# The shared expert's products moved from the start to the end of each batch (attention with a graph network, and a mixture of experts)

## The chip, the cores and the metric

One core of one Trainium2 chip runs the whole kernel. The metric is the device time of one execution in microseconds (us). Engines are called by their names in the profile: PE (TensorE; PEld is its weight load), DVE (VectorE), ACT (ScalarE), POOL (GpSimd) and SP (SyncE, which issues most DMAs).

## What is computed

Eight batches of 256 tokens with 128 features each. `out = x + attention(xn) + ffn(xn)`, with `xn = layernorm(x)`. The reference, cut to what matters:

```python
# attention: 16 heads of 64, then two rounds of a graph network over adj
attn = softmax(mask(q @ k.T));  out = attn @ v
adj = clip(attn + eye, 0, 1);   deg = adj.sum(-1)
for l in range(2):              # feats starts as v
    h = adj @ (feats @ gnn_w[l] + gnn_b[l]) / deg
    feats = gelu(h + feats)
out = out + feats @ lin_w + lin_b
result = layer_norm(out @ Wo, gamma_out)
# ffn: one shared expert and 2 of 8 routed experts per token
shared = silu(xf @ Ws1) * (xf @ Ws3) @ Ws2
h = silu(xf @ We1[e]) * (xf @ We3[e])
routed = sum over the two chosen e of w[e] * (h @ We2[e])
ffn = (shared + routed) / 3
```

## The kernel before

Every engine runs one instruction stream, written out by hand, and the streams meet at semaphores. The work is a sequence of eight batches of four kinds: "first" (which also routes all tokens of all batches to experts), "second" (POOL scatters the tokens into blocks by expert with indirect DMAs, L623), five "mid" (each also computes eight blocks of 128 routed tokens) and "last" (POOL gathers the routed results with indirect DMAs, L630, and DVE combines them). In each batch 16 heads go by in eight steps `s` of two heads. The later stages are in halves of eight heads.

The order on PE is the list that `product_jobs(kind)` makes. A step holds the transposes of the exponentials (`turn`, L1434), scores of the next pair (L1505, L1508), values (`vh`, L1367 to L1369), queries and keys (`qk`), the blocks' products in a mid batch (`bturn`, `bup` L1396, `bdown` L1401), and layer one (`layer1`, L1438 to L1440). After the steps come layer two of half one (`layer2` 0 and 1, L1462 and L1464), its weighing (`weigh2` 0 and 1, L1470), layer two and weighing of half two (`layer2` 2 and 3, `weigh2` 2 and 3), and the output product (`stack`, `out`). PE takes each product in this order and waits for its inputs.

The products' results rotate through eight PSUM banks. The slot of a job in the list gives its bank, and `free_bank` (in the PE stream) makes a product wait until the reader of the job eight slots earlier is done: `READ_BY` names that reader's semaphore. So a job put in or taken out shifts which reader a later product waits for.

The shared expert is these pieces, once a batch:
- PE `gate_up` and `up`: twelve matmuls of 256 columns (L1446, which calls `split_product` at L1367 to L1369), in step 0.
- ACT `tanh` (L772) and DVE `hidden` (L1129 and L1133, each 128x512 with one operand in PSUM), in step 0. `hidden` also frees the banks of `gate_up` and `up`.
- PE `down`: eight matmuls (L1453), in step 2.
- DVE `add_down` (L1155), in step 3, which adds x and writes `ffn`. A small `memset` behind it gives `x_taken`, and SP may then load the next x (`next_x`).

The end of a batch, which the change touches, runs like this. DVE: `norms` and `scale_layer1` of half two (L1011 to L1022), then the routing's `choose_second` in the first batch (L1074 to L1086) or a block's copy and hidden values in a mid batch (L1148, L1139, L1142), `scale_weigh2` (L1177, twice), `sum_layer2` of half one (L1184), the split of the next batch's turned x, `scale_weigh2` twice and `sum_layer2` of half two (L1184). ACT: `gelu1` of half one (L797), the copies of layer one, `norm_xa`, the copies `copy_z` of layer two, `gelu1` of half two, `gelu2` (L811). POOL: four `tensor_tensor` for each half, L674 (`bias_f1`), L685, L687 and L690 (`weigh_values`), 128x1024 each, back to back. At a batch's start POOL finishes the previous batch's result (`finish`: L612, L615, L618); in the last batch the gather stands behind it.

SP in a mid batch: four blocks loaded, the last result stored, `next_x`, then four more loads with the stores between them.

Of the kernel before, what the change touches and what calls it, by code (L numbers as in the profile page):

```python
# [56 lines left out]
def product_jobs(kind):  # L57

    jobs = []
    mid, first, more = kind == "mid", kind == "first", kind != "last"  # L60
    two = lambda what, n: [(what, 2 * n), (what, 2 * n + 1)]
    for s in range(PAIRS):
        if s == 1:
            jobs.append(("vh", s))
        if s >= 1:
            jobs += two("turn", s - 1)
        if s + 1 < PAIRS:
            jobs += two("scores", s + 1)
        if s == 0 and not first:
            jobs.append(("out_turn", 0))  # L70
        if s != 1:
            jobs.append(("vh", s))
        if s + 2 < PAIRS:
            jobs.append(("qk", s + 2))
        if mid and s >= 1:
            jobs.append(("bturn", s - 1))
        if s == 0:
            jobs += [("gate_up", 0), ("up", 0)]
        if mid and s >= 2:
            jobs.append(("bup", s - 2))  # L80
        if s >= 1:
            jobs += two("layer1", s - 1)
        if s == 2:
            jobs.append(("down", 0))
        if mid and s >= 3:
            jobs.append(("bdown", s - 3))
        if first and 2 <= s <= 5:
            jobs.append(("rturn", s - 2))
        if first and s in (4, 6):
            jobs.append(("rgates", s // 2 - 2))  # L90
    jobs += two("turn", PAIRS - 1)
    if mid:
        jobs += [("bturn", 7), ("bup", 6)]
    jobs += two("layer1", PAIRS - 1)
    if mid:
        jobs.append(("bdown", 5))
    jobs += two("layer2", 0)
    if mid:
        jobs.append(("bup", 7))
    jobs += two("weigh2", 0)  # L100
    if first:
        jobs.append(("rrank", 0))
    if mid:
        jobs.append(("bdown", 6))
    jobs += two("layer2", 1)
    if more:
        jobs.append(("x_turn", 0))
    if mid:
        jobs.append(("bdown", 7))
    jobs += two("weigh2", 1)  # L110

    stack = lambda p: ("stack", p)
    part = lambda p: ("out", p)
    jobs += [("skip", n) for n in range(-(len(jobs) - 1) % BANKS)]
    jobs.append(stack(0))
    if more:
        jobs.append(("qk", PAIRS))
    jobs.append(stack(1))
    if more:
        jobs.append(("qk", PAIRS + 1))  # L120
    jobs += [stack(2), part(0), stack(3), part(1)]
    if more:
        jobs += two("scores", PAIRS)
    jobs += [stack(4), part(2), stack(5), part(3), stack(6), part(4), stack(7), part(5), part(6), part(7)]
    return jobs
# [77 lines left out]
def build(nc, x, gamma_in, Wq, Wk, Wv, gnn_w, gnn_b, lin_w, lin_b, Wo, gamma_out,  # L203
# [6 lines left out]
    with ExitStack() as ctx:  # L210
# [176 lines left out]
        def _(sp):  # L387
# [27 lines left out]
            def next_x(b, n):  # L415
                need(sp, b, "x_taken", 1)
                sp.dma_start(x_in[:], x_dram[n]).then_inc(once["x_loaded"], 16)
# [18 lines left out]
            def store_block(b, n):  # L436
                need(sp, b, "by_copied", n + 1)
                sp.dma_start(ys_rows[b.r * PER_MID + n], yb[:, n % BUFS]).then_inc(once[f"ys{n % BUFS}"], 16)
# [5 lines left out]
            for r in range(MIDS):  # L444
                b = It("mid", r)
                for n in range(BUFS):
                    load_block(b, n)
                leave_result(b, r + 1, r * 16 + 32)
                next_x(b, r + 3)
                for n in range(BUFS):  # L450
                    load_block(b, BUFS + n)
                    store_block(b, n)
                for n in range(BUFS, PER_MID):
                    store_block(b, n)
            last = It("last", None)
            leave_result(last, B - 2, 16 * (B - 1))
            need(sp, last, "bdown", 0)
# [250 lines left out]
        def _(act):  # L708
# [20 lines left out]
            def read(b, kind, n):  # L729

                need(act, b, kind, n + 1)
                return bank(kind, n, b.kind)
# [29 lines left out]
            def copy_l1(b, h):  # L762
                src = read(b, "layer1", h)
                if h == 0:
                    act.wait_ge(once["o_w_split"], 1)
                nc.scalar.copy(l1[:, h, :, :], src[:, 0:T * VHW].rearrange("p (t d) -> p t d", t=T)
                               ).then_inc(sem["layer1_copied"], 1)

            def tanh(b):
                src = read(b, "gate_up", 0)  # L770
                need(act, b, "down", 0)
                nc.scalar.activation(hid[:], src, ACT.Tanh, scale=0.5).then_inc(sem["tanh_done"], 1)  # L772
# [56 lines left out]
            def batch(b):  # L829
# [5 lines left out]
                for s in range(PAIRS):  # L835
                    if s == 1:
                        copy_vh(b, s)
                    if s >= 1:
                        copy_et(b, 2 * s - 2)
                        copy_et(b, 2 * s - 1)  # L840
                    if s != 1:
                        copy_vh(b, s)
                    if s + 2 < PAIRS:
                        copy_qk(b, s + 2)
                    if s + 1 < PAIRS:
                        exps(b, 2 * s + 2)
                    if mid and s >= 1:
                        copy_bx(b, s - 1)
                    if s == 0:
                        tanh(b)  # L850
                    if mid and s >= 2:
                        block_tanh(b, s - 2)
                    if s + 1 < PAIRS:
                        exps(b, 2 * s + 3)
                    if s >= 1:
                        copy_l1(b, 2 * s - 2)
                        copy_l1(b, 2 * s - 1)
                    if first and 2 <= s <= 5:
                        copy_rx(b, s - 2)
                    if first and s in (4, 6):  # L860
                        exp_gates(b, s // 2 - 2)
# [5 lines left out]
                gelu1(b, 0)  # L867
                copy_l1(b, H - 2)
                copy_l1(b, H - 1)
                if more:  # L870
                    norm_xa(b)
                copy_z(b, 0)
# [24 lines left out]
            for r in range(MIDS):  # L897
                batch(It("mid", r))
# [4 lines left out]
        def _(dve):  # L903
# [309 lines left out]
            def batch(b):  # L1213
# [4 lines left out]
                for s in range(PAIRS):  # L1218
                    if s >= 1:
                        set_diagonal(b, s)  # L1220
                    if s == 3:
                        add_down(b)
                    if mid and s >= 4:
                        copy_by(b, s - 4)
                    if s + 1 < PAIRS:
# [8 lines left out]
                        split_qk(b, s + 2)  # L1234
                    if s == 0 and not first:
                        finish_norm(b)
                    if s == 0:
                        hidden(b)
                    if mid and s >= 2:
                        block_hidden(b, s - 2)  # L1240
                    if first and s == 0:
# [25 lines left out]
                    block_hidden(b, 6)  # L1267
                norms(b, 1, link)
                scale_layer1(b, 1, link)
                if first:  # L1270
                    choose_second(b, link)
                if mid:
# [4 lines left out]
                if first:  # L1277
                    copy_ranks(b)
                sum_layer2(b, 0)
                if mid:  # L1280
                    copy_by(b, 6)
                if more:
# [296 lines left out]
```

## Time and profile before

| | us |
|---|---|
| median of 3 runs | 686.45 (684.45 to 686.58) |
| the profiled execution | 688.92 |
| its span, first to last instruction | 686.8 |
| busy PE, DVE, ACT, POOL | 557.8, 489.9, 435.9, 303.1 |
| mean granted TensorE clock | 0.944 of 2.4 GHz |

The busy times are shares of the whole span. No engine is busy all the time, and the stages have different limits, so the time of a change must be read from the stage in which it acts. In the rows of a timeline the two numbers at the front are the start and the duration in us, and a bracket at the end says how long the engine was idle before and which instruction released it. A name such as L1184 is a line of the kernel.

### The profile page before, as it was taken

What the parts mean: (1) busy time and instruction counts of PE and PEld (TensorE: products, weight loads), DVE (VectorE), ACT (ScalarE), POOL (GpSimd) and SP (SyncE); (2) the same over time, 40 slices, a digit from 0 to 9 for tenths busy, and PEclk for the clock granted to TensorE, in tenths of its full rate; (3) what the DMA queues carried; (4) which work ended last, traced back from release to release, by engine and by line L of the source; (5) the groups of instructions that cost most, each with busy time, mean ns of one, the idle gap of its engine ahead of it and who ended that gap; (6) DMA issues with size and microseconds to landing.
All of it is one profiled execution on the core that took longest, in us unless ns stands there. A gap on an engine that the chain in (4) does not pass through costs nothing.

```text
span 686.8 us, 13935 instructions
## 1 busy us (share of the span) xinstructions
PE 557.8 (81%) x4591; PEld 501.4 (73%) x4591; DVE 489.9 (71%) x1521; ACT 435.9 (63%) x1250; POOL 303.1 (44%) x205
## 2 busy tenths in 40 slices
PE   4689569880889978999789987999789997996373
PEld 3578458770688977899688986899688986885262
DVE  4598997742777678766877679766877679646565
ACT  4578437781369855788459864687459875696141
POOL 4624741477932066111911057111821148277871
PEclk9899979996899999999999999999999999999697
DMA  8300000111031312113030312213040220043001
GB/s 238 143 9 1 1 0 2 43 51 32 0 94 46 94 34 86 44 41 96 9 112 16 89 41 69 59 40 93 9 116 9 74 63 12 14 108 80 17 1 31
DMA packets 48389, 36.37 MB, mean 53 GB/s; under 512 B 5952, under 2 KB 46016, under 8 KB 48064
## 3 DMA queue, kind: packets, MB, share of 16 engines
q1 hardware_dynamic: 45984, 30.77, 15.3%
q0 software_dynamic: 2048, 4.20, 2.2%
q8 instruction: 38, 0.62, 0.4%
q10 hardware_dynamic: 288, 0.52, 0.2%
q14 instruction: 31, 0.25, 0.1%
HBM read 26.17 MB, written 9.31 MB: 52 GB/s over the span
## 4 chain that ended last, share of the span: by engine, by line
PE 44%; DVE 22%; POOL 11%; ACT 11%; issue 10%; DMA 1%; POOLq 0%; SPq 0%; DVEq 0%
PE psum L1367 6%; POOL rows L630 5%; PE psum L1396 4%; PE psum L1369 4%; PE psum L1368 4%; POOL xs L623 4%; DVE h L1022 4%; PE psum L1434 3%; DVE h L1184 3%; PE psum L1477 3%; PE psum L1462 3%; PE psum L1505 2%; PE psum L1438 2%; ACT work L749 2%; PE psum L1439 2%
## 5 line engine op out<-in xcount | busy, mean ns | idle before, releaser
L749 ACT ACTIVATE work<-work,negmax 128x128 f32<-128x128 f32 (+1 forms) x256 | 114.6, 455 | 24.0 <-DVE negmax L983 23.9
L666 POOL TENSOR_TENSOR h<-vh,b_row 128x1024 f32<-128x1024 f32 x16 | 35.9, 2249 | 157.2 <-ACT vh L759 157.2
L1462 PE MATMUL psum<-et,f 128*64 128x256 f32 x256 | 52.0, 469 | 53.7 <-ACT f L797 53.7
L1003 DVE COPY_PREDICATED work<-ident,D 128x512 f32<-128x512 uint32 x64 | 47.1, 736 | 23.5 <-issue 23.5
L1462 PEld LDWEIGHTS psum<-et,f 128*64 128x64 f32 x256 | 22.2, 160 | 56.3 <-issue 56.3
L823 ACT CAST of_t_hi<-psum 128x512 fp32r<-128x512 f32 x64 | 37.4, 588 | 37.8 <-PE psum L1477 37.8
L995 DVE TENSOR_TENSOR of_t_lo<-psum,of_t_hi 128x512 fp32r<-128x512 f32 x64 | 43.8, 687 | 24.0 <-ACT of_t_hi L823 23.6
L1438 PE MATMUL psum<-vh,et 128*128 128x130 f32 x256 | 51.5, 283 | 8.6 <-ACT vh L759 5.6
L754 ACT COPY et<-psum 128x384 f32<-128x384 f32 x128 | 56.2, 502 | 2.0 <-PE psum L1434 2.0
L1434 PE MATMUL psum<-ident,work 128*128 128x128 f32 x384 | 52.5, 273 | 3.5 <-DVE work L1003 3.4
L1022 DVE TENSOR_TENSOR h<-l,h 128x1024 f32<-128x1024 f32 x16 | 36.4, 2276 | 25.7 <-POOL h L666 25.2
L612 POOL TENSOR_TENSOR rstd<-var_eps,minus_half 128x2 f32<-128x2 f32 x8 | 5.7, 712 | 110.1 <-DVE var_eps L924 110.1
L674 POOL TENSOR_TENSOR h<-f,b_row 128x1024 f32<-128x1024 f32 x16 | 39.6, 2478 | 32.3 <-ACT f L797 32.3
L980 DVE CUSTOM_DVE_ANT_0 work<-psum,mask 128x256 f32<-128x256 f32 x128 | 53.7, 419 | 0.0
L990 DVE TENSOR_TENSOR qk_lo<-psum,qk_hi 128x384 fp32r<-128x384 f32 x64 | 35.4, 553 | 25.5 <-ACT qk_hi L741 25.3
L797 ACT ACTIVATE f<-h 128x1024 f32<-128x1024 f32 x16 | 16.9, 1057 | 56.3 <-DVE h L1022 56.2
L1367 PE MATMUL psum<-of_t_hi,o_w_lo 128*128 128x256 f32 x128 | 41.4, 324 | 13.7 <-DVE of_t_lo L995 13.7
L749 ACT ACTIVATION_READ_ACCUMULATOR work<-work,negmax 128x1 f32 x256 | 50.7, 198 | 0.0
L1439 PE MATMUL psum<-vh,et 128*128 128x130 f32 x256 | 49.8, 276 | 0.0
L1440 PE MATMUL psum<-vh,et 128*128 128x130 f32 x256 | 49.7, 276 | 0.0
L816 ACT COPY work<-psum 128x512 f32<-128x512 f32 x32 | 18.8, 588 | 47.9 <-PE psum L1464 47.9
L1438 PEld LDWEIGHTS psum<-vh,et 128*128 128x128 f32 x256 | 39.1, 192 | 13.7 <-issue 9.7
(230 smaller groups left out, 1967.3 us busy)
## 6 DMA issues: line engine op xcount, KB each, us to landing
blk<-in_L_ffn_We SPq DMA_DIRECT2D x120, 128.0 KB, 2.2
xb<-xs SPq DMA_DIRECT2D x40, 64.0 KB, 1.8
ys_rows<-yb SPq DMA_DIRECT2D x40, 64.0 KB, 1.9
xs<-f SPq DMA_DIRECT2D x2, 1024.0 KB, 7.2
x_in<-in_L_attn_x SPq DMA_DIRECT2D x8, 128.0 KB, 2.2
res<-yx SPq DMA_DIRECT2D x7, 128.0 KB, 1.8
blk<-res SPq DMA_DIRECT2D x7, 128.0 KB
out<-blk SPq DMA_DIRECT2D x7, 128.0 KB
```

The source lines that it names most:

```text
L749: nc.scalar.activation(e, e, ACT.Exp, bias=negmax[:, h, t:t + 1], scale=1.0, accum_out=D[:, h, t:t + 1]).then_inc(sem["exp_done"], 1)
L754: nc.scalar.copy(et[:, h, :], src[:, 0:3 * P]).then_inc(sem["et_copied"], 1)
L980: V.tensor_tensor_reduce(ex[:, h % 4, 1:3, :].rearrange("p k j -> p (k j)"), src[:, P:3 * P], mask1[:], 1.0, MASKED, ALU.add, ALU.max, mx[ ...
L995: V.tensor_tensor(of_t[1][:, p % STACKS, :], bank("stack", p, b.kind), plain(of_t[0][:, p % STACKS, :]), ALU.subtract).then_inc(sem["stack ...
L1003: V.copy_predicated(ex[:, r:r + 2, 0:3:2, :], ident[:].bitcast(U32).unsqueeze(1).unsqueeze(1).to_broadcast([P, 2, 2, P]), bc(D[:, 2 * p:2 ...
L1022: V.tensor_tensor(h1[:, :, hs, :], weighed, h1[:, :, hs, :], ALU.add).then_inc(sem["layer1_sum"], 1)
L1367: pe.matmul(out, a_at(a[1]), b_at(b[0]), start=start, stop=False)
L1434: ins = pe.transpose(dst[:, k * P:(k + 1) * P], ex[:, i % 4, k, :], ident[:])
L1438: pe.matmul(dst[:, 0:VHW], et[:, i, 0:P], vh[:, 0, i, :], start=True, stop=True)
L1439: pe.matmul(dst[:, VHW:2 * VHW], et[:, i, P:2 * P], vh[:, 0, i, :], start=True, stop=False)
L1440: ins = pe.matmul(dst[:, VHW:2 * VHW], et[:, i, 2 * P:3 * P], vh[:, 1, i, :], start=False, stop=True)
L1462: pe.matmul(dst[rows, at:at + T * P], f1[:, 0, h, :], et[:, h, 0:2 * P], start=True, stop=False)
```

## The change

The shared expert's work goes to the end of the batch. On PE `gate_up` and `up` come behind the last heads of layer one and ahead of `layer2` 0, and `down` behind `weigh2` 0 and 1, ahead of `rrank` (first batch), `bdown` 6 (mid) and `layer2` 2. On ACT `tanh` comes behind the last copies of layer one. On DVE `hidden` comes behind `scale_layer1` of half two, ahead of `choose_second` and the blocks' copies, and `add_down` behind `sum_layer2` of half one. On SP `next_x` of a mid batch goes behind all loads and stores of the batch.

```diff
@@ product_jobs
-        if s == 0:
-            jobs += [("gate_up", 0), ("up", 0)]
...
-        if s == 2:
-            jobs.append(("down", 0))
...
     if mid:
         jobs.append(("bdown", 5))
+    jobs += [("gate_up", 0), ("up", 0)]
     jobs += two("layer2", 0)
     if mid:
         jobs.append(("bup", 7))
     jobs += two("weigh2", 0)
+    jobs.append(("down", 0))
     if first:
         jobs.append(("rrank", 0))
@@ sync
                 leave_result(b, r + 1, r * 16 + 32)
-                next_x(b, r + 3)
...
                 for n in range(BUFS, PER_MID):
                     store_block(b, n)
+                next_x(b, r + 3)
@@ scalar
-                    if s == 0:
-                        tanh(b)
...
                 copy_l1(b, H - 2)
                 copy_l1(b, H - 1)
+                tanh(b)
                 if more:
                     norm_xa(b)
@@ vector
-                    if s == 3:
-                        add_down(b)
...
-                    if s == 0:
-                        hidden(b)
...
                 norms(b, 1, link)
                 scale_layer1(b, 1, link)
+                hidden(b)
                 if first:
                     choose_second(b, link)
...
                 sum_layer2(b, 0)
+                add_down(b)
                 if mid:
                     copy_by(b, 6)
```

## Rows read from the trace of the kernel before

**Rows 1.** The page, the chain that ended last, shares by engine and by line

```profile
PE 44%; DVE 22%; POOL 11%; ACT 11%; issue 10%; DMA 1%; POOLq 0%; SPq 0%; DVEq 0%
PE psum L1367 6%; POOL rows L630 5%; PE psum L1396 4%; PE psum L1369 4%; PE psum L1368 4%; POOL xs L623 4%; DVE h L1022 4%; PE psum L1434 3%; DVE h L1184 3%; PE psum L1477 3%; PE psum L1462 3%; PE psum L1505 2%; PE psum L1438 2%; ACT work L749 2%; PE psum L1439 2%
```

**Rows 2.** Busy time by stretch, fourth and fifth mid batch: length, PE, PEld, DVE, ACT, POOL, clock

```profile
436.40:514.50 78.10, 70.99 (x604) 65.07 (x605) 57.89 (x176) 54.85 (x161) 26.05 (x13) 0.98 0.20 59
514.50:590.40 75.90, 69.43 (x605) 63.85 (x606) 57.08 (x176) 54.98 (x161) 26.93 (x13) 1.00 0.12 36
```

**Rows 3.** Timeline of the second mid batch's start, all engines

```profile
285.31 0.58 ACT L772 ACTIVATE hid<-psum 128x512 f32<-128x512 f32 x1
285.93 0.69 DVE L1129 SCALAR_TENSOR_TENSOR hid<-hid,psum 128x512 f32<-128x512 f32 x1 [0.17 <-ACT hid L772]
...
286.72 0.69 DVE L1133 TENSOR_TENSOR hid<-hid,psum 128x512 f32<-128x512 f32 x1
287.14 0.86 ACT L754 COPY et<-psum 128x384 f32<-128x384 f32 x2
287.69 0.30 PEld L1438 LDWEIGHTS psum<-vh,et 128*128 128x128 f32 x2 [0.25 <-DVE hid L1133]
```

**Rows 4.** Busy time by stretch, step 2 of the same batch, columns as in rows 2

```profile
292.54:298.81 6.27, 6.27 (x56) 5.83 (x56) 4.86 (x26) 5.48 (x20) 0.11 (x1) 1.00 0.05 16
```

**Rows 5.** The chain that ended last, the down product in that step

```profile
294.77 0.89 PE psum L1453 x8
```

**Rows 6.** Timeline of the end of the same batch, DVE, POOL and PE

```profile
332.36 2.82 DVE L1022 TENSOR_TENSOR h<-l,h 128x1024 f32<-128x1024 f32 x1
334.18 3.05 POOL L690 TENSOR_TENSOR l<-l,vh 128x1024 f32<-128x1024 f32 x1
336.08 1.28 DVE L1177 TENSOR_TENSOR f<-psum,rG 128x512 f32<-128x512 f32 x2
336.41 0.66 PE L1462 MATMUL psum<-et,f 128*64 128x256 f32 x4 [3.26 <-ACT f L797]
337.18 2.35 POOL L674 TENSOR_TENSOR h<-f,b_row 128x1024 f32<-128x1024 f32 x1
337.40 3.22 DVE L1184 TENSOR_TENSOR h<-h,f 128x1024 f32<-128x1024 f32 x1
342.35 1.93 POOL L687 TENSOR_TENSOR l<-l,negmax 128x1024 f32<-128x1024 f32 x1
344.35 2.21 POOL L690 TENSOR_TENSOR l<-l,vh 128x1024 f32<-128x1024 f32 x1
344.56 3.08 DVE L1184 TENSOR_TENSOR h<-h,f 128x1024 f32<-128x1024 f32 x1
```

**Rows 7.** Busy time by stretch, half a us there: the clock is the third number from the end

```profile
337.50:338.00 0.50, 0.50 (x5) 0.37 (x3) 0.50 (x1) 0.00 (x0) 0.50 (x1) 0.50 0.00 0
```

**Rows 8.** Timeline of the end of the fifth mid batch, POOL and DVE

```profile
576.98 1.92 POOL L687 TENSOR_TENSOR l<-l,negmax 128x1024 f32<-128x1024 f32 x1
577.60 2.39 DVE L1184 TENSOR_TENSOR h<-h,f 128x1024 f32<-128x1024 f32 x1
```

**Rows 9.** Timeline of the first batch: DVE at its start, POOL and DVE at its end

```profile
32.99 0.69 DVE L1129 SCALAR_TENSOR_TENSOR hid<-hid,psum 128x512 f32<-128x512 f32 x1 [0.81 <-ACT hid L772]
...
87.07 2.34 POOL L674 TENSOR_TENSOR h<-f,b_row 128x1024 f32<-128x1024 f32 x1 [2.25 <-ACT f L797]
89.59 1.98 DVE L1080 TENSOR_TENSOR rows<-rows 128x128 f32<-128x128 f32 x1
```

**Rows 10.** The page, costliest groups: the copy that sets the diagonal

```profile
L1003 DVE COPY_PREDICATED work<-ident,D 128x512 f32<-128x512 uint32 x64 | 47.1, 736 | 23.5 <-issue 23.5
```

**Rows 11.** Timeline of the last batch: POOL at its start, DVE and POOL at its end

```profile
597.00 0.74 POOL L618 TENSOR_TENSOR yx<-yx,ffn 128x256 f32<-128x256 f32 x1
...
660.92 1.91 POOL L687 TENSOR_TENSOR l<-l,negmax 128x1024 f32<-128x1024 f32 x1
661.37 2.55 DVE L1184 TENSOR_TENSOR h<-h,f 128x1024 f32<-128x1024 f32 x1
```

## The prediction, made before the result was known

> **What bounds the kernel now.** I read the page's chain first [rows 1]. PE carries 44% of it, and the two indirect DMA lines of POOL, L623 in the second batch and L630 in the last, together 9%. So three regimes must be told apart: steps bound by PE, two batches that wait for POOL's scatter and gather, and ends of batches with a chain through several engines. Then I read the batches one by one. The fourth mid batch lasts 78.10 us and the fifth 75.90, with the same work on every engine [rows 2]; the reason is found at their ends, below.
>
> In a mid batch's steps PE is the bound: in step 2 it is busy 6.27 of 6.27 us, while ACT is busy 5.48 [rows 4]. What is taken off PE there shortens the batch. At the batch's start PE waits: layer one's first weight load is released by `hidden`, which frees its bank [rows 3].
>
> At the end the reader should see that DVE and POOL take turns. DVE's sum L1184 is issued at 337.40 but ends only at 340.62, 1.1 after POOL's L674 ended (339.53); the other L1184, issued at 344.56, ends at 347.64, again 1.1 after a POOL instruction, L690 at 346.56 [rows 6]. An operation of DVE with two inputs in SBUF waits until POOL's current instruction is over. In the fifth mid batch the second sum was issued at 577.60, before L687 ended (578.90), took its turn there and ended at 579.99 [rows 8]. In the second mid batch it came 0.28 after L687's end (344.28) and had to wait for the whole next one [rows 6]. That is the 2.2 us between the batches. Two operations with one PSUM input, L1177, ran through POOL's L690 in 1.28, or 0.64 each, unhindered [rows 6].
>
> **The start of a mid batch.** Removed are `gate_up` and `up` on PE (in a gap, worth nothing by themselves), `tanh` (0.58 on ACT, about 0.5 of it to the next start) and `hidden` (285.93 to 287.41, 1.48). Layer one then waits for the first copy of `et`, which ended near 287.57 (half of the pair at 287.14 [rows 3]) and now comes 0.5 sooner, so PE starts at about 287.15 and not 287.69: -0.54. The scores no longer stand behind L928's bank; the diagonal's copy can start only when the exponentials allow, and may meet POOL's result product, with some tenths of slack.
>
> **Step 2.** `down` is 0.89 on the chain [rows 5] and goes wholly: -0.89. ACT leaves 0.79 idle in that step [rows 4] and is 0.5 earlier from the start on, so it allows the 1.43 of both. `add_down` was hidden behind PE in mid batches. Five mid batches: 5 x -1.43 = -7.2.
>
> **The end of a mid batch.** `gate_up` and `up` fall where PE waits for `gelu1`; I count 0, and if that cover goes, layer two of half one is late by tenths while ACT's next `gelu1` is far off. `tanh` is also in a wait of ACT. `hidden` is not: DVE frees at 335.18 (end of L1022 [rows 6]), `hidden` takes 1.48 [rows 3], and block 5's copy behind it, a quarter of the columns of L1129, I estimate at 0.28. `down` needs `hidden`, and its bank needs that copy: it starts at about 337.0. It takes 0.89, and `bdown` 6, half as many matmuls, about 0.45. Queued behind is layer two of half two, which could start at 336.41 [rows 6] and now starts at about 338.4: 2.0 late. ACT's copies, the weighing and DVE's second sum follow it.
>
> That does not cost 2.0. The sum would be issued at about 346.56 and not 344.56, and POOL's L690 ends at 346.56 [rows 6]. Before, it was waiting for just that. The first sum slips by `hidden`'s 1.48, from 337.40 to 338.88, still ahead of 339.53, so POOL's own sequence stays as it is. I charge 0.1 a batch (bounds 0 and 0.5): +0.5. But the turn that the fifth mid batch caught is out of reach, since even 1 us later than there misses it: +2.2. `add_down` (one input in PSUM) fits in DVE's wait for layer two.
>
> TensorE's clock: layer two of half two began after 3.26 idle, and shortly behind that the granted clock was 0.50, that is 1.2 GHz instead of 2.4 [rows 6, 7]. The idle time becomes nearly 4 us, so I expect the fall in every mid batch; the cost is in the charge above, as the shift was measured from a batch that had it.
>
> **SP.** `next_x` leaves a place where it held back four block loads; these wait for `bdown` anyway. It now stands behind eight stores and ahead of the next batch's loads, costing one issue on SP of some tenths, hidden by most of a step. The x it loads is wanted a whole batch later. 0.
>
> **The first batch** is DVE's: `hidden` began after 0.81 idle [rows 9], so up to 0.81 + 1.48 = 2.3 goes, and with `add_down` some 0.5 more: -2.8. At its end `hidden` stands ahead of `choose_second`, which PE awaits (`rrank`) before layer two. Its ops L1074 to L1078 ran just before POOL's L674 at 87.07; L1080, behind it, took 1.98 for 128x128 [rows 9]. Shifted by 1.48, five operations with two inputs (L1074, L1076, L1077, L1079, L1080) stand behind L674, and each waits for one POOL instruction. POOL's four are about 2.35, 1.93, 1.93 and 2.2 long [rows 6], with four short DVE turns of 0.3 between: 87.07 + 8.4 + 1.2 = 96.7, and the fifth at 97.0, against 91.57 now (end of L1080). So PE is 5.3 late and, as DVE's later operations are then undisturbed, I take +4.7. The bounds are 1.5, its mere length, and 5.3. Net +1.9.
>
> The Trainium skill (SBUF — State Buffer, section "Who interferes with whom") says that a DVE instruction with at most one SBUF input outside the two-port modes doesn't contend with GpSimd. By that, `hidden` and `add_down` are never held, as L1177 wasn't; the rule speaks against this change only in `choose_second`, where it counts the five operations with two SBUF inputs, L1074's form among them, which no row shows being held. Without L1074 among the held, the sum would be about 1.1 better.
>
> **The second batch** is POOL's: the scatter starts when DVE has set the slots, with `hidden` ahead. The gain lies between 0 and 1.5; DVE's counting now meets POOL's L615 and L618 and takes turns with them, so I take -0.4. Its end is like a mid one, absorbed.
>
> **The last batch** waits for the gather, which starts behind L618 (597.00 [rows 11]). Nothing taken off before that counts; the diagonal's copy, now 0.5 earlier, may slip in between POOL's two operations and hold L618 by its 0.73 [rows 10]: +0.65, bounds 0 and 0.75. At the end the second sum was issued at 661.37, before L687's end at 662.83 [rows 11], and has 1.46 of room. `down` makes it about 1.1 later: +0.1 if it still catches its turn, +2.2 if not.
>
> **Sum** against the profiled execution, 688.92 (span 686.8): -7.2 + 0.5 + 2.2 + 1.9 - 0.4 + 0.75 = -2.3, so 686.6. The median of the runs is 2.5 lower than that execution; taken off the median, 686.45 - 2.3 = **684.2**. About 0.3% (2.06 us) is what a measurement of this kernel can tell from no change.
>
> **Rivals.**
> 1. *Slower: PE's delay isn't absorbed.* At `down`, PE stands for `hidden` in every batch; if the half clock lasts through `down` and all of layer two, or DVE is later than I think, the second sum is issued after POOL's end (346.56 + shift), and from that point each us counts. One us in the second, five mid and the last batch is +7: 691.2. For it: I find the two times equal to a tenth. Against: the sum then runs at once, and in the fifth mid batch the clock, with 1.00 [rows 2], didn't fall at all. Chance 0.13.
> 2. *No queue of turns in the first batch.* If the five operations mostly slip past POOL, the first batch ends with -2.8 + 1.5 and the second may give its 1.5: 684.2 - 3.2 - 1.1 = 679.9. Against: L1080's row. Chance 0.17.
> 3. *More turns lost.* Unprofiled runs spread by 2.1, one turn's size. If they catch two turns in mid batches now, and the last batch also misses, it is +2.2 + 2.2: 688.6, no change. Chance 0.15.
> 4. *The steps don't pass it on*: ACT takes over as bound, and a mid batch gives 0.6 and not 1.43: +4.2, 688.4. Against: its idle time [rows 4]. Chance 0.1.
>
> My forecast has 0.45; within its own spread of about 1.5 us it lies past the 0.3% about six times in ten. Faster: 0.27 + 0.17 and a little of 3 and 4, 0.47. Same: 0.39. Slower: 0.14. The range leaves out rival 1 and the lower half of 2: 679.8 to 688.7. Where the forecast alone holds, 682.5 to 686.
>
> **What would show it.** Right: L1438's first load in a mid batch is released by `et` and about 0.5 earlier from the batch's start; steps shorter by 1.43 in all; PE's first L1453 released by DVE near 1.8 after L1022's end; L1184 of half two issued about when L690 ends, in every mid batch; L1074 to L1080 taking about 10 us in the first batch; the gather some 0.6 later from the last batch's start. Wrong: L1184 issued over 1 us after L690, or DVE's five operations at 0.3 each.

## The result, and the profile after

The changed kernel takes 690.27 us in the median (686.53 to 694.84, 20 runs), the kernel before 686.61 beside it (683.75 to 690.24, 20 runs): ratio 1.0054, interval 1.003 to 1.0077. It is slower, by about half a per cent; 684.2 was predicted. Ratios and their intervals compare fast runs alone, so they can differ a little from the ratio of the two medians. The profiled execution of the changed kernel took 693.12 with a span of 690.8, against 688.92 and 686.8.

I split both spans at the two moments of a batch at which ACT loads a table: for the exponentials (the start) and for the first gelu (the end of the steps; behind it lies the tail). All in us:

```
            first   second  mid 1  mid 2  mid 3  mid 4  mid 5  last
before      112.36  89.42   78.48  77.93  78.36  78.11  75.88   96.26
after       113.37  88.34   78.79  78.20  76.83  77.27  77.90  100.10
 steps before 73.05 40.96   44.76  44.24  44.63  44.39  44.45   42.98
 steps after  69.83 39.80   44.12  43.23  43.11  42.77  42.78   44.58
 tail before  39.31 48.46   33.72  33.69  33.73  33.72  31.43   53.28
 tail after   43.54 48.54   34.67  34.97  33.72  34.50  35.12   55.52
```

The steps of the five mid batches gave 6.46 (7.2 was expected). Their tails took 6.69 back (2.7 was expected), and the last batch 3.8 more. So against the kernel before the mid batches come out even (+0.2) and the last batch is the loss; against the forecast the mid batches are 4.7 short and the last one 3.1.

The gain of the steps sits where it was forecast: in every mid batch layer one's first weight load comes 6.95 after the batch's start and not 7.43, and from that load to the third step with a layer one it takes 10.76 and not 11.74, with `down` gone from between. The rest comes at the end of the steps, where batches of one kernel differ by up to 2.0.

The page after, the chain that ended last by engine, and the group of layer two, whose idle time (the last number, 53.7 before) has more than halved: the PE now waits earlier, at `down`.

```profile
PE 48%; DVE 22%; issue 11%; POOL 11%; ACT 6%; DMA 1%; POOLq 0%; SPq 0%; DVEq 0%; ACTq 0%
L1457 PE MATMUL psum<-et,f 128*64 128x256 f32 x256 | 51.4, 471 | 24.0 <-ACT f L795 24.0
```

Fourth and fifth mid batch, busy time by stretch (columns as in [rows 2]). PE is busier than before, with the same products, and the clock is 0.96 where it was 0.98 and 1.00.

```profile
435.53:512.80 77.27, 71.82 (x608) 65.46 (x606) 54.71 (x176) 54.66 (x161) 26.36 (x13) 0.96 0.21 59
512.80:590.70 77.90, 72.47 (x608) 65.89 (x605) 54.70 (x176) 54.66 (x161) 26.34 (x13) 0.96 0.12 35
```

The end of the second mid batch, timeline of PE, DVE and POOL, which answers to [rows 6]. L1019 is L1022 of before, L1126 and L1130 are `hidden`, L1448 `down`, L1457 layer two, L1181 the sum L1184, and L672, L685, L688 are POOL's L674, L687, L690.

```profile
331.59 2.82 DVE L1019 TENSOR_TENSOR h<-l,h 128x1024 f32<-128x1024 f32 x1
333.40 3.05 POOL L688 TENSOR_TENSOR l<-l,vh 128x1024 f32<-128x1024 f32 x1
334.33 0.67 DVE L1126 SCALAR_TENSOR_TENSOR hid<-hid,psum 128x512 f32<-128x512 f32 x1
335.11 0.69 DVE L1130 TENSOR_TENSOR hid<-hid,psum 128x512 f32<-128x512 f32 x1
335.71 0.28 DVE L1145 COPY yb<-psum 128x128 f32<-128x128 f32 x1
336.05 2.08 PE L1448 MATMUL psum<-w_down,hid 128*128 128x128 f32 x8 [3.89 <-DVE yb L1145]
337.92 1.06 PE L1396 MATMUL psum<-blk,bhid 128*128 128x128 f32 x4
338.91 1.13 PE L1457 MATMUL psum<-et,f 128*64 128x256 f32 x4
338.01 1.84 DVE L1181 TENSOR_TENSOR h<-h,f 128x1024 f32<-128x1024 f32 x1
341.58 1.92 POOL L685 TENSOR_TENSOR l<-l,negmax 128x1024 f32<-128x1024 f32 x1
343.58 2.20 POOL L688 TENSOR_TENSOR l<-l,vh 128x1024 f32<-128x1024 f32 x1
346.92 1.23 DVE L1181 TENSOR_TENSOR h<-h,f 128x1024 f32<-128x1024 f32 x1
```

PE waits 3.89 us at `down`, which then takes 2.08 and not 0.89 [rows 5]. Layer two of half two begins 4.5 after L1019's end; before it was 1.2 after L1022's. The second sum is issued 1.1 after POOL has ended its last instruction (345.78), so it finds nothing to wait for, and has nothing to be hidden behind. The clock of the same place, by stretch, before and after (the clock is the third number from the end):

```profile
337.00:340.50 3.50, 3.50 (x27) 2.82 (x25) 3.46 (x2) 0.59 (x1) 3.50 (x3) 0.51 0.00 0
```

```profile
335.25:342.00 6.75, 5.95 (x31) 4.95 (x33) 5.21 (x10) 0.42 (x2) 6.75 (x4) 0.50 0.07 19
342.00:342.50 0.50, 0.50 (x10) 0.45 (x8) 0.00 (x0) 0.42 (x1) 0.50 (x1) 1.00 0.00 0
```

1.2 GHz for 6.75 us instead of 3.5, and it now covers `down`, the block product and most of layer two (338.91 to 343.28; its last quarter runs at full clock). `hidden` itself ran beside POOL's L688 in 0.67 and 0.69, unhindered.

**The first batch** (DVE's timeline, behind `hidden`):

```profile
84.01 2.35 DVE L1071 SCALAR_TENSOR_TENSOR rows<-rows 128x128 f32<-128x128 f32 x1
86.72 1.56 DVE L1073 TENSOR_TENSOR rows<-rows 128x128 f32<-128x128 f32 x1
88.31 1.89 DVE L1074 TENSOR_TENSOR rows<-rows,rank 128x128 f32<-128x128 f32 x1
90.56 1.90 DVE L1076 TENSOR_TENSOR rows<-rows 128x128 f32<-128x128 f32 x1
92.49 0.39 DVE L1077 TENSOR_TENSOR rows<-rows 128x128 f32<-128x128 f32 x1
```

The queue of turns came as predicted: four waits, one for each of POOL's instructions, and L1077 issued at 92.49. It was shorter than predicted: POOL's four follow each other without a gap (83.87 to 92.31, 8.4), so that the 1.2 which I had added for DVE's own turns was not there, and the five operations took 8.9 and not about 10. The Trainium skill (SBUF — State Buffer, "Who interferes with whom") says that an operation with two SBUF inputs contends with a GpSimd instruction that reads SBUF; L1071, which no row of before showed held, agrees with 2.35. `hidden`, with one of its inputs in PSUM, was not held.

**The last batch** (POOL and DVE):

```profile
601.02 1.42 POOL L628 DMA_INDIRECT rows<-ys_rows,slots  x1 [0.30 <-issue]
602.74 0.95 POOL L628 DMA_INDIRECT rows<-ys_rows,slots  x1 [0.31 <-issue]
605.09 0.73 DVE L1000 COPY_PREDICATED work<-ident,D 128x512 f32<-128x512 uint32 x1 [1.20 <-issue]
605.25 1.37 POOL L628 DMA_INDIRECT rows<-ys_rows,slots  x1 [0.30 <-issue]
...
662.63 1.92 POOL L685 TENSOR_TENSOR l<-l,negmax 128x1024 f32<-128x1024 f32 x1
664.83 3.08 DVE L1181 TENSOR_TENSOR h<-h,f 128x1024 f32<-128x1024 f32 x1
```

The second sum comes 0.28 after L685's end (664.55) and waits out all of L688: 2.2. The clock has no part in it: from 652.75 to 669.50 it is 1.00. The rest, 1.56, is the gather: it begins some 0.3 later, and three of its 32 issues take 1.4 instead of 0.95, each issued just behind a copy of the diagonal (L1000, at 600.92, 605.09 and 609.29).

### The profile page after: what moved, and what is told of

It is laid out like the page before. It is cut to its first block, busy times and chain, and to the rows that moved or that the text cites. A ratio compares the mean times of both kernels' runs of the same rounds, so it can differ in the third digit from the quotient of the medians.

```text
span 690.8 us, 13935 instructions
## 1 busy us (share of the span) xinstructions
PE 569.3 (82%) x4591; PEld 508.4 (74%) x4591; DVE 478.9 (69%) x1521; ACT 434.6 (63%) x1250; POOL 304.2 (44%) x205
## 4 chain that ended last, share of the span: by engine, by line
PE 48%; DVE 22%; issue 11%; POOL 11%; ACT 6%; DMA 1%; POOLq 0%; SPq 0%; DVEq 0%; ACTq 0%
PE psum L1362 5%; POOL rows L628 5%; PE psum L1391 4%; DVE h L1019 4%; POOL xs L621 4%; PE psum L1364 4%; PE psum L1363 4%; PE psum L1429 4%; PE psum L1472 4%; PE psum L1457 3%; PE psum L1396 2%; PE psum L1433 2%; PE psum L1500 2%; PE psum L1434 2%; PE psum L1435 2%
## 5 line engine op out<-in xcount | busy, mean ns | idle before, releaser
L1457 PE MATMUL psum<-et,f 128*64 128x256 f32 x256 | 51.4, 471 | 24.0 <-ACT f L795 24.0
L1000 DVE COPY_PREDICATED work<-ident,D 128x512 f32<-128x512 uint32 x64 | 48.0, 749 | 26.8 <-issue 26.7
L1429 PEld LDWEIGHTS psum<-ident,work 128*128 128x128 f32 x384 | 44.4, 143 | 17.4 <-issue 17.1
L1019 DVE TENSOR_TENSOR h<-l,h 128x1024 f32<-128x1024 f32 x16 | 36.4, 2275 | 25.7 <-POOL h L664 25.2
L977 DVE CUSTOM_DVE_ANT_0 work<-psum,mask 128x256 f32<-128x256 f32 x128 | 53.7, 420 | 0.0
L672 POOL TENSOR_TENSOR h<-f,b_row 128x1024 f32<-128x1024 f32 x16 | 37.7, 2356 | 33.2 <-ACT f L795 33.2
L757 ACT COPY vh<-psum 128x512 f32<-128x512 f32 x64 | 37.8, 591 | 14.9 <-PE psum L1364 14.7
```

Of the source, the lines that this page charges most:

```text
L757: nc.scalar.copy(vh[:, t, 4 * q:4 * q + 4, 0:2 * DH], src.rearrange("p (h d) -> p h d", h=4)).then_inc(sem["vh_copied"], 1)
L977: V.tensor_tensor_reduce(ex[:, h % 4, 1:3, :].rearrange("p k j -> p (k j)"), src[:, P:3 * P], mask1[:], 1.0, MASKED, ALU.add, ALU.max, mx[ ...
L1000: V.copy_predicated(ex[:, r:r + 2, 0:3:2, :], ident[:].bitcast(U32).unsqueeze(1).unsqueeze(1).to_broadcast([P, 2, 2, P]), bc(D[:, 2 * p:2 ...
L1019: V.tensor_tensor(h1[:, :, hs, :], weighed, h1[:, :, hs, :], ALU.add).then_inc(sem["layer1_sum"], 1)
L1429: ins = pe.transpose(dst[:, k * P:(k + 1) * P], ex[:, i % 4, k, :], ident[:])
L1457: pe.matmul(dst[rows, at:at + T * P], f1[:, 0, h, :], et[:, h, 0:2 * P], start=True, stop=False)
```

## The experiments

**Theory**: the changed kernel doubles the stretch at 1.2 GHz behind PE's wait; `down` and layer two run in it, and this, not `hidden`'s 1.5 us, carries the second sum past POOL's last instruction. **Rivals**: the order alone (PE standing for `hidden` ahead of layer two) does it at any clock; the loss lies in the first and last batches.

### Filling PE's wait in the changed kernel

```
+FILLS, FILL_AHEAD_OF = 33, ('down', 0)
...
                 for kind, i in ORDER[b.kind]:
+                    if b.kind == "mid" and (kind, i) == FILL_AHEAD_OF:
+                        for _ in range(FILLS):
+                            pe.transpose(bank("layer2", 0, b.kind)[:, 0:P], ident[:], ident[:])
```

> The changed kernel with 33 transposes of the identity ahead of `down` in the five mid batches, into a layer-two bank that is written again right behind; nobody reads them. They fill the time in which PE waits for `hidden` (3.9 us in the second mid batch). Theory (the changed kernel pays for a second half-clock stretch, which its `down` and layer two run in, and by that its second sum comes after POOL's L688 and not before): no stretch at 0.50 around `down`, `down` takes about 0.9 and not 2.1, layer two begins about 2.0 after the time it had before and not 3.3, the sum is issued at or before L688's end in the mid batches; tails of mid batches (gelu table load to the next start) back from 34.4 on average to about 33.7 or, where a turn is caught, 31.5; 3 to 7 us faster than the changed kernel, 683 to 687. Rival one (the order alone: `down` stands between the halves, whatever the clock): the stretches go but the tails stay, within 1 us of the changed kernel. Rival two (the loss is in the first and the last batch only): the same.

Measured: 687.95, ratio to before 1.0019 (0.9989 to 1.0049), 2.4 below the changed kernel's 690.3 and less than the 3 to 7 expected; the two intervals overlap. One of its twelve executions took 1904.86, and nothing here tells why. The trace is plain where the time isn't: all five mid tails are 33.73 to 33.77, with no stretch at the half clock in them, and add up to 168.7, which is the forecast's 166.3 + 2.7. The same place follows (windows, PE, POOL, DVE). Line numbers shift from kernel to kernel: here L1467 is `down`, L1476 layer two, L695 and L698 are POOL's L685 and L688, and L1194 is the sum.

```profile
336.00:342.00 6.00, 5.90 (x58) 5.35 (x59) 4.62 (x10) 2.04 (x5) 6.00 (x4) 1.00 0.09 25
```

```profile
333.45 3.06 POOL L698 TENSOR_TENSOR l<-l,vh 128x1024 f32<-128x1024 f32 x1
336.10 1.16 PE L1467 MATMUL psum<-w_down,hid 128*128 128x128 f32 x8 [0.30 <-DVE yb L1158]
337.63 0.66 PE L1476 MATMUL psum<-et,f 128*64 128x256 f32 x4
341.66 1.92 POOL L695 TENSOR_TENSOR l<-l,negmax 128x1024 f32<-128x1024 f32 x1
344.15 2.80 DVE L1194 TENSOR_TENSOR h<-h,f 128x1024 f32<-128x1024 f32 x1
```

I count from the start of POOL's L690 ahead of layer two (333.45 here). Layer two begins at 4.18; it was 2.23 before and 5.51 in the changed kernel. So my "2.0 late" is right for the order (1.95) and wrong for the kernel (3.28): the difference is the clock. The rival of the order alone falls, for the mid batches. The sum is issued at 10.70, against 13.52 in the changed kernel.

How far is a tail's length the second sum's doing? In all 60 mid batches of the twelve traces of this study POOL's L690 starts 9.67 to 9.69 after the tail's start, and in 53 of them the next batch starts 10.54 to 10.58 after the second sum's end. So in those the tail is long or short by that sum alone; the other seven are named below.

### The kernel itself once more

> The changed kernel itself once more, for a second trace of the same work and as a yardstick on the same chip. Theory (a second stretch at the half clock puts the second sum behind POOL's end): in each mid batch with about 6.75 us at the half clock the second sum is issued 0.5 to 1.5 us after the end of L688's counterpart and the tail is 34.3 to 35.2; in each with about 3.25 it is issued before that end and the tail is 33.7. First batch tail near 43.8, last batch near 100. The time 4 us above the kernel before. Rival (the tails are set by something else): tails and stretches do not go together.

Measured: 690.51, ratio 1.0039 (1.0012 to 1.0067); tails 34.65, 34.84, 34.98, 33.71, 34.57, the short one with the short stretch (494.00 to 497.50). With the two kernels below that keep the change in mid batches, four traces hold 20 of them. Thirteen have 6.75 to 7 us at the half clock, sums issued 0.65 to 1.3 after POOL's end, and tails of 34.5 to 35.1. Seven have 3.25 to 3.5 us, sums issued 0.05 to 0.4 before that end, and tails of 33.7 to 33.8. No exception.

### `down` behind both weighings

```
-    jobs.append(("down", 0))           # behind weigh2 of half one
     ...
     jobs += two("weigh2", 1)
+    jobs.append(("down", 0))           # add_down behind the splits of q and k
```

> The changed kernel with `down` behind both halves' weighing, ahead of the stack, in all batches, and `add_down` on DVE behind the last split of the next queries and keys. Layer two of half two no longer stands behind PE's wait for `hidden`. Theory: layer two of half two is late only by what DVE's `hidden` delays, the second sum is issued before POOL's L688 ends, mid tails go to about 33.7 (or 31.5 where they catch a turn), the last batch gives back the 2.2 of its missed turn; `down` is then in PE's own tail, up to 0.9 to the next batch. Sum 4 to 8 us faster than the changed kernel, 682 to 686. Rival one (it is `hidden`'s 1.5 us on DVE and not PE's wait): the tails stay at 34.4, no gain. Rival two (clock only): the wait of PE is shorter, its stretch half as long, some 2 us.

Measured: 690.49, ratio 1.0062 (1.0033 to 1.0091), no gain, though its profiled execution (span 684.1) was the shortest of its twelve. In the trace PE's wait is as long as ever, since block 5's copy stands behind `hidden` on DVE:

```profile
334.02 1.22 PE L1414 MATMUL psum<-blk,bhid 128*128 128x128 f32 x4 [3.90 <-DVE yb L1157]
```

Three of five mid batches have the long stretch and tails of 34.3 to 34.6, two the short one and 33.7. Both things count: the wait is 3.9 whatever stands behind it, and `down` behind it makes it dearer. With `down` gone from behind the wait, the sum of a batch with the long stretch is issued 12.2 to 12.5 after POOL's L690 started (13.0 to 13.6 with the change), at POOL's last end within 0.15. With the short stretch it is 11.3, so the stretch still costs 1. And in those three batches 11.15 pass from the sum's end to the next batch instead of 10.56: the sum is no longer late, but the work behind it is. The last batch is back at 96.05, though its gather is as late as with the change. It catches its turn again, and from the sum's end to the end of the kernel it takes 21.3 and not 22.8 as before: the kernel before has 3.5 us at 1.2 GHz there (664.75 to 668.25), this one none. The first batch has grown to 115.84 (tail 46.12). That this and the long stretches make the median is likely, not shown.

### The first and the last batch as before

LATE names the kinds of batch that have the change; the first of these lines is the changed kernel, the other two are the two runs.

```
-LATE = ('first', 'second', 'mid', 'last')
+LATE = ('second', 'mid', 'last')        # the first batch as before
+LATE = ('first', 'second', 'mid')       # the last batch as before
```

> The changed kernel, but in the first batch the shared expert stands where it stood before (`gate_up`, `up`, `tanh`, `hidden` in step 0, `down` in step 2, `add_down` in step 3). Theory of the prediction: the first batch lost 4.7 at its end to five operations of DVE that wait for POOL's one by one, and won 2.8 to 3.3 in its steps; undone, the batch goes back from 113.4 to 112.4 and the time falls by 1.0. Rival (that queue costs nothing, as `down` at the half clock is the reason): the batch gets longer than 113.4, since the gain of the steps is lost.

Measured: 688.21, 1.002 (0.9988 to 1.0052): 2 below the changed kernel, by overlapping intervals. Its own first batch took 115.27, against 112.36 before: this batch differs from execution to execution by up to 2.6 us, all of it by the end of its first step. Over all traces, five with the old place have steps of 72.6 to 75.2 and tails of 39.3 to 40.5 (mean length 113.7); four with the change's place have 69.8 to 72.4 and 43.5 to 44.3 (mean 114.8). So the steps won 2.8 and the tail lost 3.9; I had said -2.8 and +4.7. The net cost of 1 us is smaller than the spread inside each group and is not shown by itself.

> The changed kernel, but in the last batch the shared expert stands where it stood before. Theory: in the last batch the second sum, issued 0.3 after POOL's L685 ended, missed its turn and waited for all of L688, and the colder TensorE clock came on top: undone, the last batch goes back from 100.1 to about 96.5 and the time falls by 3.0 to 3.8. Rival one (it is the gather, which starts later by what the fifth mid batch leaves queued): 99 and more stays. Rival two (the last batch's length changes from execution to execution by a turn whatever the order): no difference beyond 1 us in the timed runs.

Measured: 688.61, ratio 1.0011 (0.9971 to 1.0052), in runs that spread from 682.2 to 693.9. By the ratios that is 3.0 below the changed kernel, by the medians 1.7, and the intervals overlap, so the times alone don't decide (3.0 to 3.8 was expected). In the trace the last batch takes 96.06. What I had expected of a colder clock is wrong: the changed kernel's clock was 1.00 around that sum. The gather shows the pattern best: in every trace with the change in the last batch (seven) it ends 49.8 to 50.0 after the batch's start with three issues held; in every one without it (five read) at 48.3 to 48.4 with none held (one issue of 1.94 to 1.98 is in all twelve). Both losses of the last batch are the change's.

### The kernel before, with its wait filled

```
+FILLS, FILL_AHEAD_OF = 27, ('layer2', 2)      # the loop of the first filled run; nothing else is changed
```

> The kernel before with 27 transposes of the identity ahead of layer two of half two in the five mid batches (their output is overwritten, nobody reads it), in PE's wait of 3.3 us for the second gelu. Nothing else. Theory (the half clock that follows this wait lengthens layer two of half two, and that is what makes DVE's second sum come 0.3 us after the end of POOL's L687): no stretch at 0.50 at the ends of mid batches, layer two of half two 4.4 long falls to about 2.8, the sum is issued about 1.5 us sooner, before L687 ends, and takes the earlier turn, so the mid tails fall from 33.7 to about 31.5 as the fifth had: 4 x 2.2, 6 to 9 us faster than the kernel before. Rival one (ACT's copies or DVE's chain set the sum's time): sum issued at the same time, tails 33.7, no change. Rival two (turns are caught at random): tails mixed as before.

Measured: 677.66, ratio 0.987 (0.9837 to 0.9903). All five mid tails are 31.43 to 31.47. The clock, PE, POOL and DVE at the end of the second mid batch:

```profile
331.50:337.50 6.00, 5.79 (x59) 5.45 (x60) 5.97 (x8) 3.04 (x6) 6.00 (x3) 1.00 0.08 22
```

```profile
328.28 3.11 PE L1550 MATMUL psum<-ident 128*128 128x128 f32 x27
329.46 3.07 POOL L698 TENSOR_TENSOR l<-l,vh 128x1024 f32<-128x1024 f32 x1
331.71 0.66 PE L1476 MATMUL psum<-et,f 128*64 128x256 f32 x4 [0.32 <-ACT f L805]
337.68 1.92 POOL L695 TENSOR_TENSOR l<-l,negmax 128x1024 f32<-128x1024 f32 x1
338.29 2.39 DVE L1194 TENSOR_TENSOR h<-h,f 128x1024 f32<-128x1024 f32 x1
```

Layer two begins 2.25 after POOL's L690 (here L698) started, as in the kernel before (2.23), so the fillers moved nothing but the clock. The sum is issued at 8.83, where it was 10.38, and 1.3 ahead of the end at 339.60. In the kernel before, then, a half clock of 3.5 us cost a turn of 2.2 in four of five batches. And the fifth, which I had read as a batch that caught its turn and whose clock was 1.00, caught it because its clock was 1.00.

### The load of x alone

```
-                next_x(b, r + 3)       # between the two groups of block loads
                 ...
+                next_x(b, r + 3)       # behind the stores
```

> The kernel before with one part of the change alone: the load of the x of the third batch on stands behind the stores of the blocks instead of between the two groups of block loads. Theory: nothing waits for it, every batch's length within 0.1 us where the same turns are caught. Rival (it frees or holds block loads): PE or ACT wait for blocks in step 0 or 1 of the mid batches, their steps part changes by more than 0.3.

Measured: one execution, 686.67; the parts of mid batches before the tail are 44.24 to 44.52, as before. Tails: 33.70, 31.43, 33.68, 33.71, 31.44, short exactly where no stretch at the half clock stands. The load costs nothing.

### The change in the second and mid batches, filled

The fillers of the first experiment, and the change for those two kinds alone.

> The change in the second and the mid batches alone (first and last as before), with 33 fillers ahead of `down` in mid batches as in the first filled run. Theory: the steps of each mid batch give their 1.4, tails 33.7, the second batch gives 1 to 3 (steps 1.1, and its second sum may catch a turn), the first and last stay at 112 to 115 and 96: the sum is 4 to 7 us below the kernel before. Rival (the gain of the steps is eaten elsewhere whatever the clock does): not more than 2 us below it.

Measured: 684.4, ratio 0.9972 (0.9941 to 1.0003): 2 below before by an interval that still holds no change, not 4 to 7. Batches of 76.50 to 77.97 with tails of 33.73 to 33.75. The steps' gain is there, but with layer two 2.0 late no batch can catch the earlier turn, and the kernel before catches it now and then. Even warm, the place of `hidden` costs that.

### Another place for the same work

```
     jobs += two("weigh2", 0)
+    jobs += [("gate_up", 0), ("up", 0)]   # was ahead of layer2 of half one
     ...
     jobs += two("weigh2", 1)
+    jobs.append(("down", 0))
```

On ACT `tanh` stands ahead of the second gelu, on DVE `hidden` behind the first sum and `add_down` behind the last split of q and k; `next_x` stands as in the change.

> A different place for the same work in all batches: `gate_up` and `up` behind the weighing of half one, in PE's wait ahead of layer two of half two; `tanh` ahead of the second gelu; `hidden` on DVE behind the first sum, where DVE waits for layer two; `down` behind both halves' weighing; `add_down` ahead of the third split of the stack. No filler. Theory: PE's wait there falls from 3.9 to about 2.4 and `hidden` no longer stands ahead of block 5's copy, so layer two of half two begins as in the kernel before, the second sum is issued before the end of POOL's L688 (at latest where it was before, 0.3 behind L685); steps keep their 1.4 to 1.6 a batch, the first batch has neither its queue of turns nor the old `hidden`: 109 to 110 instead of 112 to 113. Together 8 to 14 us faster than the kernel before (672 to 678). If the clock does not fall after 2.4 us, mid tails go to 31.5; if it does, 33.7 stay. Rival (`hidden`'s time on DVE is the cost wherever it stands): mid tails above 34, no gain over the changed kernel. Rival two (`down` in PE's last stretch costs its whole 0.9 a batch): 4 us less of the gain.

Measured: 682.57, ratio 0.9941 (0.9905 to 0.9978), not 672 to 678. PE's wait was cut to 1.3 and no half clock came ahead of the sum. But now DVE was late by `hidden` (L694 is POOL's L687, L1193 the sum):

```profile
340.51 1.92 POOL L694 TENSOR_TENSOR l<-l,negmax 128x1024 f32<-128x1024 f32 x1
342.52 3.28 DVE L1193 TENSOR_TENSOR h<-h,f 128x1024 f32<-128x1024 f32 x1
```

In four of five batches the sum missed the turn by some 0.1, PE waited 2.3 for what follows it, and the half clock came behind (346.50 to 350.00). From the sum's end to the next batch it took 12.0 to 12.1 and not 10.56: tails 35.2. The one that caught it had 31.68.

Then `hidden` alone was moved once more on DVE, in mid batches:

```
+                if b.kind in LATE and mid:
+                    hidden(b)
                 sum_layer2(b, 0)
-                if b.kind in LATE:
+                if b.kind in LATE and not mid:
                     hidden(b)
```

> The re-placed order of the last study (`gate_up` and `up` in PE's wait ahead of layer two of half two, `down` behind both weighings), with one thing changed: in mid batches `hidden` stands on DVE ahead of the first sum and not behind it. There the first sum waits for POOL's L672 anyway, 2.2 us, and `hidden` takes 1.5. In that study the second sum was issued at 342.52, 0.09 behind the end of POOL's second instruction (342.43), in four of five mid batches. Theory: it is now issued 1.4 sooner, 1.3 ahead of that end, in all five, and the mid tails are 31.5 as in the kernel before with fillers, without any filler; steps 42.8 to 42.9 each. The mids add up to about 373 instead of 388.8 and the time is 668 to 673. Rival (the first sum misses L672 and goes one turn later): tails 35 and more, no gain over the last study.

Measured: **671.85 us, ratio 0.9781 (0.9747 to 0.9815)**, the fastest kernel here, and inside what was expected. Mid tails 31.43 to 31.45 in all five. The end of its second mid batch (windows; DVE, PE, POOL):

```profile
329.00:340.00 11.00, 9.47 (x89) 8.94 (x90) 10.82 (x16) 5.64 (x10) 10.92 (x5) 1.00 0.06 18
```

```profile
330.26 0.71 PE L1416 MATMUL psum<-blk,bhid 128*128 128x128 f32 x4 [1.32 <-DVE yb L1157]
332.01 2.37 POOL L681 TENSOR_TENSOR h<-f,b_row 128x1024 f32<-128x1024 f32 x1
332.10 0.68 DVE L1138 SCALAR_TENSOR_TENSOR hid<-hid,psum 128x512 f32<-128x512 f32 x1
332.89 0.69 DVE L1142 TENSOR_TENSOR hid<-hid,psum 128x512 f32<-128x512 f32 x1
333.49 1.98 DVE L1193 TENSOR_TENSOR h<-h,f 128x1024 f32<-128x1024 f32 x1
337.21 1.92 POOL L694 TENSOR_TENSOR l<-l,negmax 128x1024 f32<-128x1024 f32 x1
337.82 2.38 DVE L1193 TENSOR_TENSOR h<-h,f 128x1024 f32<-128x1024 f32 x1
```

`hidden` stands where the first sum would wait for L681 anyway: the sum, issued 1.3 later, still ends 1.1 after L681, as it did when it was issued early. `gate_up` and `up` do as useful work what the fillers did. In its trace the mid batches are 15.1 shorter than before: 9.1 in the tails, 6.0 in the steps.

## Why the prediction was wrong

**Right.** The steps: 1.29 a mid batch against 1.43, and 0.5 and 1.0 at the two places where 0.54 and 0.89 were forecast. The queue of turns in the first batch: +4 against +4.7, net +1.0 against +1.9. The second batch: -1.1 against -0.4. SP's moved load: 0. The order's own delay of layer two: 1.95 against 2.0, in part by luck, since PE began `down` 1.64 after L1022's counterpart and not 1.8, and took 1.53 from there to layer two with the clock full, not 1.34. The fifth mid batch's lost turn. The absorption: it holds wherever the sum is issued before POOL's last end [rows 6].

**The step that failed** is the one on TensorE's clock: "I expect the fall in every mid batch; the cost is in the charge above, as the shift was measured from a batch that had it". The wait grew from 3.26 to 3.89, and most batches then had not one stretch of 3.5 at 1.2 GHz but 6.75. I had priced `down` at 0.89 and `bdown` 6 at 0.45 from warm rows; there they took 2.08 and 1.06. Layer two was 3.3 late instead of 2.0, and the sum came 3.1 later instead of 2.0 (13.52 after POOL's start, against 10.38), while the room was exactly 2.0. Mid batches: +4.0 over the forecast's sum in the tails, 0.7 in the steps. The fall itself I had right: it came in all 20 mid batches with the change. Its length, and what would stand inside it, I had wrong.

I had read the fact that speaks loudest and drawn the wrong line from it: the fifth mid batch, clock 1.00, was 2.2 shorter. It was not a batch that happened to be early; the clock is what decided the turn. PE's wait was 3.26 in all five, so the wait alone doesn't tell which batch falls; but where I forecast a longer wait I had no row for how long its fall would last, and the second sum stood 0.28 from a turn [rows 6]. I used that turn only as 2.2 lost in one batch.

**The last batch**: "1.46 of room", of which `down` was to take 1.1, was used up: counted from POOL's L690, the sum was issued at 10.38 instead of 8.63, 1.75 later and not 1.1, so 0.28 too late, +2.2, the case I named. `down` ahead of layer two did it, at full clock: with `down` behind both weighings the turn is caught again. The gather was priced at +0.65 and cost +1.56: I counted the one copy ahead of it and not those that meet its issues later.

**The rivals.** Rival 1, slower, PE's delay not absorbed because "the half clock lasts through `down` and all of layer two", is what happened in the mid batches, with most of layer two in the stretch. That its time (691.2) is so near is partly luck: it charged 1 us to each of seven batches, where the mid tails were 0.8 over the forecast each, the second batch nothing, and the last batch 3.1 by a turn and its gather, not by the clock. It had 0.13, because I held the clock of the fifth mid batch against it, a batch whose wait the change also lengthens. Rival 3's last batch came too. Rivals 2 and 4 are excluded by the traces: the queue of turns is there, and the steps gave 1.29.

What stays open: why a wait of 3.9 is followed in seven of twenty batches by the short stretch, and the median of the kernel with `down` late.

## What to carry to other kernels

Where two engines take turns at a shared resource, time is counted in turns: find how far each waiting instruction is from the end it must beat, on both sides, before adding up tenths. Price a product that stands behind a wait of PE at both clocks, and try filling that wait, with useful work if there is any: here fillers alone were worth 1.3%. A moved operation belongs where its engine already stands for something else.

## What the runs showed that I had not expected

- 27 products that nobody reads, put into a wait of 3.3 us, made the kernel before 8.8 us faster.
- A wait of 3.3 us on PE (3.25 or 3.26 in ten batches) was followed by 3.25 to 3.5 us at 1.2 GHz in seven and by none in three. One of 3.9 us was followed by 6.75 to 7 us in 13 of 20 batches and by 3.25 to 3.5 in seven; behind a wait of 1.3 us there, in ten batches, there was none. It isn't the wait alone: in the four batches that missed their turn by 0.1, a later wait of 2.3 was followed by 3.25 to 3.5 us at 1.2 GHz.
- A copy with a predicate that is just under way holds an issue of an indirect DMA on POOL: 1.37 to 1.42 instead of 0.95. Where the issue came first (before, L1003 at 602.18 against an issue at 601.80), the issue is not held: no issue that came first, by up to 1 us, took over 1.08.
